# Two transformer layers in split float32: where the MLP stages' weights are split, and when outputs are gated and added

## The chip, the cores and the metric

The kernel runs on one core of one Trainium2 chip. The metric is the device time of one execution in microseconds. The profile is one execution of the same program, taken by the hardware profiler; its times are given from the start of its span.

## What is computed

Two conditioned transformer layers over x of 4 batches x 512 tokens x 288 channels. Cut to what the change touches, a layer ends in

```
xn = ln(x) * (1 + sc_mlp) + sh_mlp            # per batch; sc, sh, g from the condition
layer 0:  x = x + g_mlp * (gelu(xn @ w1 + b1) @ w2 + b2)              # 288 -> 1152 -> 288
layer 1:  cw = softmax of the 2 best of 4 logits (xn @ w_gate), 0 for the others
          x = x + g_mlp * sum over 4 experts e of cw[e] * (gelu(xn @ w1[e] + b1[e]) @ w2[e] + b2[e])
```

Before it each layer has attention with 16 heads of 18 channels. Layer 1 computes all four experts for all tokens.

## The kernel before

Float32 values are multiplied by TensorE as pairs of rounded numbers (type fp32r): hi is the value rounded, lo is the value minus hi. A product is hi·hi + hi·lo + lo·hi. So each operand of a matmul, weights and activations, has to be split by some engine: a copy that rounds (hi), then a subtraction (lo).

The program is a row of blocks: setup, attention 0, `mlp` of layer 0, attention 1, `mlp` of layer 1. In a block every engine has its own list of instructions, executed in the order written, with semaphores between engines (`wait_ge`, `then_inc`). There is no planner: what is written earlier on an engine's list is done earlier, and what stands behind a waiting instruction waits too.

In `mlp` the loop is over experts `e` (one in layer 0, four in layer 1), batches `b` (4), and chunks `c` of the hidden width (9 chunks of 128). `i = e * 4 + b` counts batches of experts. TensorE (`expert`) does for each chunk `up`: 7 matmuls of 512 columns into one of three PSUM banks `ps_h` (line 1607); and, two chunks behind, `down`: 12 matmuls of 288 columns into `ps_y` (line 1621). ACT applies gelu from `ps_h` to `G` (`gelu`, line 1419). DVE splits `G` into `HHI` (cast, line 1522) and `HLO` (subtraction, line 1524) in `split_h`. `G`, `HHI` and `HLO` have three slots.

When all chunks of a batch are down, DVE's `accumulate` does three rows of four instructions: y = ps_y + b2 (line 1533, which frees `ps_y` for the next batch's first `down`), y = y * gates (line 1537), X = X + cw * y (line 1543, or 1548 in layer 0). Only then does it come to the next batch's chunk 0.

During expert 0 the next batch's x is prepared: `statistics` on DVE after chunk 0 (lines 1448 and 1452), four tiny instructions on POOL (`coefficients`, lines 1345 to 1353), `normalise` on ACT after chunk 1 (line 1397), transposes on TensorE at chunks 3 to 5 (line 1578) into the one bank `ps_ln`, `modulate` on DVE from `ps_ln` after chunks 3 to 5 (line 1463), `x_hi` on ACT at chunks 4 to 6 (lines 1403 and 1406), `x_lo` on POOL (line 1372) and `x_lo_rest` on DVE after chunk 7 (line 1469). In layer 1 TensorE then computes the logits (`route_logits`, line 1595), DVE ranks the experts (`rank_experts` after chunk 0, `weigh_experts` after chunk 2), and ACT computes their exp after chunk 1 (line 1412), for which its function table is loaded, and gelu's again after it.

The weights of expert e + 1 lie in the slot of `W1`, `W2` that expert e - 1 used. SP loads them in six pieces into two staging slots `raw`. POOL's `split_piece` does hi (line 1365) and lo (line 1367) of each piece; POOL comes to expert 1's weights when it has done the x of all batches, and to those of expert 2 and 3 when `y_full` says that expert 0 and 1 are through. Layer 0's `mlp` has POOL split the weights of the next attention as well (class `AttentionWeights`, lines 1381, 164, 166, 172), after the x of all batches.

Of the kernel before, what the change touches and what calls it, by code (L numbers as in the profile page):

```python
# [7 lines left out]
ALU = mybir.AluOpType  # L8
# [62 lines left out]
class AttentionWeights:  # L71


    def __init__(self, ctx, sem, sb, L, S):
# [22 lines left out]
        self.lo_step = sem(f"lo_step{l}")  # L97
# [51 lines left out]
    def lo_vector(self, dve, picks):  # L149
        for n, (hi, lo, src, rows) in enumerate(self.pieces()):  # L150
            dve.wait_ge(self.hi_step, n + 1)
            if lo is not None:
                dve.tensor_tensor(lo, src, f(hi), ALU.subtract)
            else:
                for one, its_src in ([(hi[:, :, :, j], src[:, :, :, j]) for j in range(2)]
                                     if len(src.shape) == 4 else [(hi, src)]):
                    dve.scalar_tensor_tensor(out=one, in0=f(one), scalar=picks[0:rows, :], in1=its_src,
                                             op0=ALU.mult, op1=ALU.add)

    def lo_pool(self, pool, picks):  # L160
        for n, (hi, lo, src, rows) in enumerate(self.pieces()):
            pool.wait_ge(self.hi_step, n + 1)
            if lo is not None:
                pool.tensor_tensor(lo, src, f(hi), ALU.subtract).then_inc(self.lo_step, 1)
            else:
                pool.tensor_scalar(hi, f(hi), picks[0:rows, :], 1.0, ALU.mult, ALU.mult
                                   ).then_inc(self.lo_step, 1)
        n_pieces = n + 1
        pool.wait_ge(self.lo_step, n_pieces)
        for hi, lo, src, rows in self.pieces():  # L170
            if lo is None:
                pool.tensor_tensor(hi, f(hi), src, ALU.add)
# [1015 lines left out]

def mlp(nc, sem, sb, pb, L, S, following):
# [7 lines left out]
    with ctx:  # L1197
# [59 lines left out]
        hi_split = s("hi_split")  # L1257
        split_done = s("split_done")
# [16 lines left out]
        PIECE_DMAS = [1, 1, 3, 1, 1, 1]  # L1275

        ahead = AttentionWeights(ctx, sem, sb, following, S) if following else None

# [45 lines left out]
        def piece(e, n):  # L1324

            k, stage = e % n_slots, raw[:, n % 2, :]
            if n < 2:
                hi = W1[k][:, n, :]
                return stage, hi, stage, hi, W1[k][:, 2 + n, :]
            if n == 2:  # L1330
                lo = W1[k][2 * CR:3 * CR, 4, :]
                return stage[0:3 * CR, :], W1[k][0:3 * CR, 4, :], stage[2 * CR:3 * CR, :], lo, lo
            a, z = RUNS[n - 3]
            src = stage[:, 0:C * (z - a)].rearrange("p (k n) -> p k n", n=C)
            hi = W2[k][:, 0, a:z, :]
            return src, hi, src, hi, W2[k][:, 1, a:z, :]
# [3 lines left out]
        def _(pool):  # L1340
# [15 lines left out]
            def split_piece(e, n):  # L1356
                m = (e - 1) * NPIECES + n
                slot, there = arrived(e, n)
                src, hi, lo_src, lo_hi, lo = piece(e, n)
                pool.wait_ge(raw_in[slot], there)  # L1360


                if m:
                    pool.wait_ge(split_done, m)
# [26 lines left out]
        def _(act):  # L1391
# [43 lines left out]
        def _(dve):  # L1435
# [19 lines left out]
            def modulate(b, c):  # L1455
                if b >= 2 and c == 0:
                    dve.wait_ge(xs_lo, 2 * (b - 1))
                    dve.wait_ge(xs_hi, 4 * (b - 1))
                    dve.wait_ge(xs_lo_rest, b - 1)
                rows = (P, P, CR)[c]  # L1460
                dst = xt_rest[:, :] if c == 2 else xt[:, c, :]
                dve.wait_ge(ln_full, ln_use(b, c) + 1)
                dve.tensor_scalar(dst, ps_ln[0:rows, :], modT[0:rows, 3, c, b:b + 1],  # L1463
# [307 lines left out]
```

## Time and profile before

| what | value |
|---|---|
| three runs | 1520.52, 1523.3, 1511.9 us, median 1520.52 |
| the profiled execution | 1520.84 us, span 1518.8 us |
| busy share of the span | TensorE 86%, DVE 55%, ACT 38%, POOL 30% |
| mean granted clock of TensorE | 0.906 |
| HHI_m cast (line 1522), 180 of 128x512 | mean 501 ns |
| HLO_m subtraction (line 1524), 180 of 128x512 | mean 749 ns |
| loads of raw weights (raw_m), 12 of 576 KB | 3.9 us from issue to landing (median) |

The layer 0 MLP lies at 441.7 to 572.4 us of the span, the layer 1 MLP at 963.7 to its end, so together they are about 45% of it. A row of the view by windows gives a stretch from a to b, its length, and for each engine the time it was busy and its number of instructions; then the clock that TensorE was granted, as a share of 2.4 GHz, the share of time that the core's DMA engines were busy, and their rate. "Busy" on TensorE is modelled, since matmuls overlap; an engine's idle time and what ended it are told in other views.

### The profile page before, as it was taken

Reading aid. Unit: us, or ns where it says so; the run is one execution under the profiler, and the core shown is the slowest. Engines: PE = TensorE matmul, PEld = TensorE weight load, DVE = VectorE, ACT = ScalarE, POOL = GpSimd, SP = SyncE. Lnnn points to the kernel's source line nnn. Section 1 sums busy time; section 2 is a strip of 40 time slices with the busy share of each in tenths; the row PEclk is TensorE's granted clock in tenths of the full one; section 3 lists DMA queues with packets and bytes.
Section 4 is the critical chain, followed back from the end, with each engine's and each line's share of the span. In section 5 each row is a group of like instructions: output and inputs, shape, how many; then the busy total and the mean of one; then the engine's idle time right before and its main releaser. Section 6 shows DMA issues by size and latency. Waiting matters only on the chain. (4 is left out here: it accounts for less than half of the span.)

```text
span 1518.8 us, 18949 instructions
## 1 busy us (share of the span) xinstructions
PE 1303.2 (86%) x7033; PEld 906.3 (60%) x7033; DVE 827.7 (55%) x1615; ACT 574.5 (38%) x1097; POOL 454.0 (30%) x437
## 2 busy tenths in 40 slices
PE   6449999889969984599999898799878995999998
PEld 1335445444358873454454443688767985898897
DVE  2426677757425554165666573355765447455445
ACT  2213667656723312136666566233221221212221
POOL 1444345352632333331333346211631005000000
PEclk9665999979999996779999899799898997999999
DMA  6001111111220000011111121100211001000000
GB/s 212 17 24 47 60 42 62 52 38 55 82 63 1 1 1 16 31 50 62 44 52 52 44 95 32 63 1 0 79 32 47 1 1 47 1 0 1 17 16 32
DMA packets 36573, 59.71 MB, mean 39 GB/s; under 512 B 5791, under 2 KB 19604, under 8 KB 36482
## 3 DMA queue, kind: packets, MB, share of 16 engines
q1 hardware_dynamic: 36482, 58.50, 11.6%
q8 instruction: 56, 0.92, 0.2%
q14 instruction: 35, 0.29, 0.1%
HBM read 27.49 MB, written 2.41 MB: 20 GB/s over the span
## 5 line engine op out<-in xcount | busy, mean ns | idle before, releaser
L905 DVE TENSOR_REDUCE neg_max_a<-ps_m 128x1 f32<-128x512 f32 x512 | 329.9, 686 | 219.0 <-PE ps_m L583 218.5
L725 ACT ACTIVATE probs_a<-ps_e 128x512 f32<-128x512 f32 x512 | 272.4, 595 | 115.3 <-PE ps_e L571 114.3
L1419 ACT ACTIVATE G_m<-ps_h,b1T 128x512 f32<-128x512 f32 x180 | 123.1, 688 | 475.2 <-PE ps_h L1607 475.2
L1522 DVE CAST HHI_m<-G_m 128x512 fp32r<-128x512 f32 x180 | 90.2, 501 | 249.7 <-ACT G_m L1419 249.5
L1621 PE MATMUL ps_y<-W,HHI_m 128*128 128x288 f32 x864 | 183.0, 305 | 26.0 <-DVE HLO_m L1524 20.5
L583 PE MATMUL ps_m<-STK 54*128 54x512 f32 x512 | 164.7, 477 | 34.6 <-DMA STK<-src 19.8
L1621 PEld LDWEIGHTS ps_y<-W,HHI_m 128*128 128x128 f32 x864 | 148.1, 196 | 38.0 <-issue 25.3
L571 PE MATMUL ps_e<-STK 55*128 55x512 f32 x512 | 152.2, 500 | 14.5 <-ACT probs_a L725 14.3
L651 PE MATMUL ps_x<-Wqkv,XS 128*128 128x432 f32 (+1 forms) x448 | 122.8, 428 | 28.6 <-POOL XS L1018 22.5
L1607 PE MATMUL ps_h<-XS_m,W 128*128 128x512 f32 (+1 forms) x567 | 141.9, 394 | 0.0
L1524 DVE TENSOR_TENSOR HLO_m<-G_m,HHI_m 128x512 fp32r<-128x512 f32 x180 | 134.8, 749 | 6.2
L1621 PE MATMUL ps_y<-W_m,HHI_m 128*128 128x288 f32 x576 | 117.9, 298 | 16.7 <-DVE HLO_m L1524 16.3
L1621 PE MATMUL ps_y<-W,HLO_m 128*128 128x288 f32 x432 | 130.6, 302 | 0.0
L651 PEld LDWEIGHTS ps_x<-Wqkv,XS 128*128 128x128 f32 (+1 forms) x448 | 97.2, 227 | 51.0 <-POOL XS L1018 24.1
L583 PEld LDWEIGHTS ps_m<-STK 54*128 54x128 f32 x512 | 76.0, 201 | 79.6 <-DVE neg_max_a L905 47.7
L571 PEld LDWEIGHTS ps_e<-STK 55*128 55x128 f32 x512 | 58.2, 187 | 109.0 <-ACT probs_a L725 71.4
L1607 PEld LDWEIGHTS ps_h<-XS_m,W 128*128 128x128 f32 (+1 forms) x567 | 102.9, 188 | 18.6
L1621 PEld LDWEIGHTS ps_y<-W_m,HHI_m 128*128 128x128 f32 x576 | 95.8, 190 | 24.1 <-issue 19.9
L996 POOL TENSOR_SCALAR src<-qkt 72x512 fp32r<-72x512 f32 x64 | 39.3, 614 | 194.5 <-ACT qkt L783 133.3
L1607 PE MATMUL ps_h<-XS_m,W_m 128*128 128x512 f32 (+1 forms) x378 | 94.0, 393 | 0.0
L1621 PE MATMUL ps_y<-W_m,HLO_m 128*128 128x288 f32 x288 | 85.4, 296 | 0.0
L1621 PEld LDWEIGHTS ps_y<-W,HLO_m 128*128 128x128 f32 x432 | 84.5, 196 | 0.0
(180 smaller groups left out, 1705.1 us busy)
## 6 DMA issues: line engine op xcount, KB each, us to landing
STK<-src SPq DMA_DIRECT2D x384, 72.0 KB
raw_m<-in_L_cond_w SPq DMA_DIRECT2D x12, 576.0 KB, 3.9
W_raw<-in_L_cond_w SPq DMA_DIRECT2D x8, 576.0 KB, 5.6
X<-in_x SPq DMA_DIRECT2D x1, 2304.0 KB, 14.8
gates<-mod_rows SPq DMA_DIRECT2D x4, 576.0 KB, 4.0
out<-X SPq DMA_DIRECT2D x4, 576.0 KB, 3.0
wm<-in_L_cond_w_mod SPq DMA_DIRECT2D x1, 1728.0 KB
wm<-in_L_cond_w_adaln SPq DMA_DIRECT2D x1, 1728.0 KB
```

The costliest lines, as they stand in the source:

```text
L571: pe.matmul(ps_e[:, e % E_RING, :], STK[g][rows, 1, pr, P * i:P * i + P], STK[g][rows, 0, pr, :], start=True, stop=True).then_inc(exp_full, 1)
L583: mm = pe.matmul(ps_m[:, jl, :], STK[g][rows, 0, pr, P * i:P * i + P], STK[g][rows, 1, pr, :], start=True, stop=True)
L651: mm = pe.matmul(ps[:, 0:HALF], XS[0:r, x, P * i:P * i + P], Wqkv[0:r, w, HALF * h:HALF * h + HALF], start=(n == 0), stop=(n == len(PAIRS) ...
L725: act.activation(probs[:, tile % 3, pr, jl, :], ps_e[:, e % E_RING, :], ACT.Exp, scale=SCALE).then_inc(exp_done, 1)
L905: dve.reduce_max(neg_max[:, group % 2, jl, pr, i:i + 1], ps_m[:, jl, :], AX, negate=True).then_inc(max_done, 1)
L996: return pool.tensor_scalar(dst, source, 1.0, 1.0, ALU.mult, ALU.mult)
L1419: act.activation(G[:, c % 3, :], ps_h[:, c % 3, :], ACT.Gelu_apprx_tanh, bias=S["b1T"][l][:, NHC * e + c:NHC * e + c + 1]).then_inc(gelu_d ...
L1522: dve.tensor_copy(HHI[:, c % 3, :], G[:, c % 3, :]).then_inc(h_hi, 1)
L1524: dve.tensor_tensor(HLO[:, c % 3, :], G[:, c % 3, :], f(HHI[:, c % 3, :]), ALU.subtract).then_inc(h_lo, 1)
L1607: mm = pe.matmul(ps_h[:, c % 3, :], W1[e % n_slots][0:r, w, P * c:P * c + P], XS[b][0:r, x, :], start=(m == 0), stop=(m == len(PAIRS) - 1))
L1621: mm = pe.matmul(ps_y[:, k, 0:C], h[:, c % 3, cols], w2[:, w, c, :], start=(c == 0 and m == 0), stop=(c == NHC - 1 and m == 2))
```

## The change

Everything is in `mlp` and in `AttentionWeights`.

- POOL no longer splits any weights in `mlp`. ACT does the hi of each piece (`weight_hi`, at chunks 5 to 7), DVE the lo in two halves (`weight_lo`, one half after each of the chunks 6, 7, 8, so 12 halves in 4 batches). The pieces of expert e + 1 are all split during expert e. The next attention's nine pieces are split one per free chunk in layer 0, by ACT and DVE.
- SP's loads wait for `w_lo`; TensorE waits for the W1 pieces of an expert at its start and for all pieces before its first `down`.
- `modulate` moves from DVE to ACT, after the gelu of chunks 4 to 6, ahead of `x_hi`. `normalise` comes after chunk 2 in place of 1, the exp after chunk 5 in place of 1.
- `accumulate` is cut in three: `take` (y = ps_y + b2) stays behind the batch, `gate` comes after chunk 1 of the next batch, `add` after its chunk 2.
- The ranking is cut up and moved: logits taken after chunk 1, compared after 3, ranked after 4, weighed after 6.

```diff
+FREE_CHUNKS = (6, 7, 8)
...
-                        sp.wait_ge(split_done, m - 1)
+                        sp.wait_ge(w_lo, 2 * (m - 1))
...
-            def split_piece(e, n):
-                ...
-                pool.tensor_scalar(hi, src, 1.0, 1.0, ALU.mult, ALU.mult).then_inc(hi_split, 1)
-                pool.wait_ge(hi_split, m + 1)
-                pool.tensor_tensor(lo, lo_src, f(lo_hi), ALU.subtract).then_inc(split_done, 1)
...
-            if ahead:
-                pool.wait_ge(xs_lo, 2 * (B - 1))
-                ahead.arrived(pool)
-                ahead.hi(pool, lambda hi, src: pool.tensor_scalar(hi, src, 1.0, 1.0, ALU.mult, ALU.mult))
-                ahead.lo_pool(pool, S["picks"])
-            for e in range(1, E):
-                if e >= 2:
-                    pool.wait_ge(y_full, (e - 1) * B * TB)
-                for n in range(NPIECES):
-                    split_piece(e, n)
...
+            def modulate(b, c):
+                if b >= 2 and c == 0:
+                    act.wait_ge(xs_lo, 2 * (b - 1))
+                    act.wait_ge(xs_lo_rest, b - 1)
+                rows = (P, P, CR)[c]
+                dst = xt_rest[:, :] if c == 2 else xt[:, c, :]
+                act.wait_ge(ln_full, ln_use(b, c) + 1)
+                act.activation(dst, ps_ln[0:rows, :], ACT.Identity, bias=modT[0:rows, 2, c, b:b + 1],
+                               scale=modT[0:rows, 3, c, b:b + 1]).then_inc(ln_free, 1)
+
+            def weight_hi(e, n):
+                m = (e - 1) * NPIECES + n
+                slot, there = arrived(e, n)
+                hi, src, _ = piece(e, n)
+                act.wait_ge(raw_in[slot], there)
+                act.activation(hi, src, ACT.Copy).then_inc(w_hi, 1)
...
                         gelu(e * B + b, e, c)
-                        if e == 0 and c == 1:
+                        if e == 0 and c == 2 and b + 1 < B:
+                            normalise(b + 1)
+                        if e == 0 and c in (4, 5, 6) and b + 1 < B:
+                            modulate(b + 1, c - 4)
+                            x_hi(b + 1, c - 4)
+                        if e == 0 and c == 5:
                             weights_exp(b)
-                            if b + 1 < B:
-                                normalise(b + 1)
-                        if e == 0 and c in (4, 5, 6) and b + 1 < B:
-                            x_hi(b + 1, c - 4)
+                        if c in FREE_CHUNKS and ahead:
+                            n = 3 * b + c - FREE_CHUNKS[0]
+                            if n < n_ahead:
+                                if n == 0:
+                                    ahead.arrived(act)
+                                ahead.hi_one(act, n)
+                        if e + 1 < E:
+                            for n in range(NPIECES):
+                                if divmod(2 * n, 3) == (b, c + 1 - FREE_CHUNKS[0]):
+                                    weight_hi(e + 1, n)
...
+            def weight_lo(e, k):
+                n, half = divmod(k, 2)
+                lo, src, hi = piece(e, n)[2][half]
+                dve.wait_ge(w_hi, (e - 1) * NPIECES + n + 1)
+                dve.tensor_tensor(lo, src, f(hi), ALU.subtract).then_inc(w_lo, 1)
...
                     for c in range(NHC):
-                        split_h(e * B + b, c)
-                        if e > 0:
-                            continue
-                        if c == 0:
-                            if b + 1 < B:
-                                statistics(b + 1)
-                            if E > 1:
+                        split_h(i, c)
+                        if c == 0 and e == 0 and b + 1 < B:
+                            statistics(b + 1)
+                        if c == 1 and e == 0 and E > 1:
+                            take_logits(b)
+                        if c == 1 and i >= 1:
+                            gate(i - 1)
+                        if c == 2 and i >= 1:
+                            add(i - 1)
+                        if e == 0 and E > 1:
+                            if c == 3:
+                                compare_experts(b)
+                            if c == 4:
                                 rank_experts(b)
-                        if E > 1 and c == 2:
-                            weigh_experts(b)
-                        if c in (3, 4, 5) and b + 1 < B:
-                            modulate(b + 1, c - 3)
-                        if c == 7 and b + 1 < B:
+                            if c == 6:
+                                weigh_experts(b)
+                        if e == 0 and c == 7 and b + 1 < B:
                             x_lo_rest(b + 1)
-                    accumulate(e * B + b, e, b)
+                        if c in FREE_CHUNKS:
+                            n = 3 * b + c - FREE_CHUNKS[0]
+                            if ahead and 1 <= n <= n_ahead:
+                                ahead.lo_one(dve, S["picks"], n - 1)
+                            if e + 1 < E:
+                                weight_lo(e + 1, n)
+                    take(i, e)
+            gate(E * B - 1)
+            add(E * B - 1)
...
+                        if c == 2 and b == 0 and e >= 1:
+                            pe.wait_ge(w_lo, 2 * NPIECES * e)
                         down(i, e, c - 2)
...
-                pe.wait_ge(split_done, e * NPIECES)
+                pe.wait_ge(w_lo, 2 * (NPIECES * (e - 1) + 3))
```

## Rows read from the trace of the kernel before

**Rows 1.** Windows: start:end, length, busy (xinstructions) by engine, clock, DMA.
```profile
472.80:504.70 31.90, 30.45 (x186) 27.36 (x185) 19.08 (x43) 10.45 (x17) 5.36 (x6) 1.00 0.01 1
504.70:543.50 38.80, 32.38 (x185) 29.10 (x185) 26.50 (x43) 10.45 (x17) 23.32 (x28) 0.91 0.00 0
...
1007.50:1047.90 40.40, 37.36 (x213) 33.44 (x213) 22.14 (x68) 13.24 (x20) 4.92 (x6) 0.92 0.00 1
1047.90:1095.50 47.60, 39.80 (x213) 35.63 (x213) 34.10 (x68) 13.24 (x20) 26.29 (x18) 0.86 0.19 55
...
1124.70:1172.10 47.40, 31.14 (x173) 27.87 (x173) 31.80 (x31) 6.20 (x9) 20.85 (x12) 0.82 0.20 63
1172.10:1201.20 29.10, 29.04 (x172) 26.03 (x171) 14.62 (x31) 6.20 (x9) 0.00 (x0) 1.00 0.01 1
...
1259.50:1307.60 48.10, 31.85 (x173) 28.38 (x172) 31.67 (x31) 6.20 (x9) 20.83 (x12) 0.82 0.13 37
```

**Rows 2.** Waits of TensorE in the MLPs (layer 1, then 0): total us, times, longest.
```profile
PE ps_y L1621 <- DVE HLO_m L1524: 36.7, 6, 16.3
PE ps_ln L1595 <- DVE XS_m L1469: 4.8, 1, 4.8
...
PE ps_ln L1578 <- DVE xt_m L1463: 2.5, 3, 0.8
...
PE ps_y L1621 <- DVE XS_m L1469: 5.0, 1, 5.0
...
PE ps_ln L1578 <- ACT xn_m L1397: 3.4, 3, 1.5
```

**Rows 3.** DVE's groups, 1123.6 to 1146, then 1201 to 1230: busy us, mean ns.
```profile
L1537 DVE TENSOR_TENSOR y<-y,gates 128x288 f32<-128x288 f32 x4 | 8.1, 2084 | 0.0
...
L1537 DVE TENSOR_TENSOR y<-y,gates 128x288 f32<-128x288 f32 x4 | 1.6, 450 | 0.0
```

**Rows 4.** Timeline at the start of expert 1: start us, us, what.
```profile
1142.63 2.66 POOL L1367 TENSOR_TENSOR W<-raw_m,W 128x1152 fp32r<-128x1152 f32 x1
...
1142.86 2.98 DVE L1524 TENSOR_TENSOR HLO_m<-G_m,HHI_m 128x512 fp32r<-128x512 f32 x1
```

**Rows 5.** Groups of ACT and DVE by shape, whole span: busy us, mean ns.
```profile
L1397 ACT ACTIVATE xn_m<-X,neg_mean_rstd_m,rstd_m 128x288 f32<-128x288 f32 x24 | 13.1, 615 | 13.8 <-POOL neg_mean_rstd_m L1353 13.8
...
L1412 ACT ACT_TABLE_LOAD x4 | 5.1, 1283 | 0.1
...
L274 ACT ACTIVATE Wqkv<-raw_w_qkv 128x576 fp32r<-128x576 f32 x3 | 1.9, 697 | 0.0
...
L153 DVE TENSOR_TENSOR Wqkv<-raw_w_qkv,Wqkv 128x576 fp32r<-128x576 f32 x3 | 2.1, 754 | 1.8 <-ACT Wqkv L274 1.8
```

**Rows 6.** Timeline of layer 0, batch 1, chunks 0 to 4; four engines.
```profile
474.63 0.69 ACT L1419 ACTIVATE G_m<-ps_h,b1T 128x512 f32<-128x512 f32 x1 [5.71 <-PE ps_h L1607]
...
476.34 0.42 DVE L1522 CAST HHI_m<-G_m 128x512 fp32r<-128x512 f32 x1
...
479.77 0.67 POOL L1347 TENSOR_SCALAR neg_mean_m<-mean_var_m 128x4 f32<-128x4 f32 x1
...
481.86 2.18 ACT L1397 ACTIVATE xn_m<-X,neg_mean_rstd_m,rstd_m 128x288 f32<-128x288 f32 x4 [4.93 <-POOL neg_mean_rstd_m L1353]
...
484.10 0.66 PE L1578 MATMUL ps_ln<-ident,xn_m 128*128 128x128 f32 x4 [1.45 <-ACT xn_m L1397]
...
486.41 0.69 ACT L1419 ACTIVATE G_m<-ps_h,b1T 128x512 f32<-128x512 f32 x1 [1.22 <-PE ps_h L1607]
...
487.80 0.60 PE L1578 MATMUL ps_ln<-ident,xn_m 128*128 128x128 f32 x4
```

**Rows 7.** Windows of the logits: batch 0; batch 1; the stretch behind batch 1's.
```profile
1001.10:1004.20 3.10, 3.10 (x31) 3.10 (x29) 0.52 (x1) 0.00 (x0) 0.00 (x0) 1.00 0.00 0
...
1038.40:1042.40 4.00, 4.00 (x31) 4.00 (x29) 0.52 (x1) 0.00 (x0) 0.00 (x0) 0.78 0.02 4
1042.40:1047.90 5.50, 5.50 (x26) 5.50 (x26) 1.15 (x3) 0.00 (x0) 0.00 (x0) 0.54 0.00 0
```

More of the change, by code:

```diff
@@ L149, in lo_vector, with hi_one, lo_one @@
     def lo_vector(self, dve, picks):
[L150 to L172, printed above, removed]
+        for n, _ in enumerate(self.pieces()):
+            self.lo_one(dve, picks, n)
+    def hi_one(self, act, n):
+        hi, _, src, _ = list(self.pieces())[n]
+        act.activation(hi, src, ACT.Copy).then_inc(self.hi_step, 1)
+    def lo_one(self, dve, picks, n):
+        hi, lo, src, rows = list(self.pieces())[n]
+        dve.wait_ge(self.hi_step, n + 1)
+        if lo is not None:
+            dve.tensor_tensor(lo, src, f(hi), ALU.subtract)
+        else:
+            for one, its_src in ([(hi[:, :, :, j], src[:, :, :, j]) for j in range(2)]
+                                 if len(src.shape) == 4 else [(hi, src)]):
+                dve.scalar_tensor_tensor(out=one, in0=f(one), scalar=picks[0:rows, :], in1=its_src,
+                                         op0=ALU.mult, op1=ALU.add)
 def setup(nc, sem, sb, pb, layers, S):
@@ L1256, in mlp @@
         raw_in = [s("raw_in0"), s("raw_in1")]
-        hi_split = s("hi_split")
-        split_done = s("split_done")
+        w_hi = s("w_hi")
+        w_lo = s("w_lo")
         h_full = s("h_full")
@@ L1275, in mlp @@
         PIECE_DMAS = [1, 1, 3, 1, 1, 1]
+        HALVES = [slice(0, HID // 2), slice(HID // 2, HID)]
         ahead = AttentionWeights(ctx, sem, sb, following, S) if following else None
+        n_ahead = len(list(ahead.pieces())) if ahead else 0
         def arrived(e, n):
@@ L1328, in piece @@
                 hi = W1[k][:, n, :]
-                return stage, hi, stage, hi, W1[k][:, 2 + n, :]
+                halves = [(W1[k][:, 2 + n, z], stage[:, z], hi[:, z]) for z in HALVES]
+                return hi, stage, halves
             if n == 2:
-                lo = W1[k][2 * CR:3 * CR, 4, :]
-                return stage[0:3 * CR, :], W1[k][0:3 * CR, 4, :], stage[2 * CR:3 * CR, :], lo, lo
+                hi, rows = W1[k][0:3 * CR, 4, :], slice(2 * CR, 3 * CR)
+                lo = W1[k][rows, 4, :]
+                return hi, stage[0:3 * CR, :], [(lo[:, z], stage[rows, z], lo[:, z]) for z in HALVES]
             a, z = RUNS[n - 3]
             src = stage[:, 0:C * (z - a)].rearrange("p (k n) -> p k n", n=C)
-            hi = W2[k][:, 0, a:z, :]
-            return src, hi, src, hi, W2[k][:, 1, a:z, :]
+            hi, lo = W2[k][:, 0, a:z, :], W2[k][:, 1, a:z, :]
+            if z - a > 1:
+                mid = (z - a) // 2
+                parts = [(slice(0, mid), slice(None)), (slice(mid, z - a), slice(None))]
+            else:
+                parts = [(slice(0, 1), slice(0, C // 2)), (slice(0, 1), slice(C // 2, C))]
+            return hi, src, [(lo[:, k2, n2], src[:, k2, n2], hi[:, k2, n2]) for k2, n2 in parts]
         @block.gpsimd
@@ L1453, in statistics @@
                 mv.then_inc(mv_done, 1)
[L1455 to L1463, printed above, removed]
-                                  modT[0:rows, 2, c, b:b + 1], ALU.mult, ALU.add
-                                  ).then_inc(ln_free, 1)
             def x_lo_rest(b):
@@ L1470, in x_lo_rest, with take_logits @@
                                   ALU.subtract).then_inc(xs_lo_rest, 1)
-            def rank_experts(b):
+            pairs = [(lo, hi) for hi in range(4) for lo in range(hi)]
+            def take_logits(b):
                 dve.wait_ge(ln_full, ln_use(b, 3) + 1)
@@ L1477, in rank_experts, with compare_experts @@
                                 ).then_inc(ln_free, 1)
+            def compare_experts(b):
                 dve.wait_ge(ln_free, ln_use(b, 3) + 1)
-                pairs = [(lo, hi) for hi in range(4) for lo in range(hi)]
                 for n, (lo, hi) in enumerate(pairs):
@@ L1514, in split_h @@
                 dve.wait_ge(gelu_done, n + 1)
[L1515 to L1521 removed]
+                if c >= 3:
+                    dve.wait_ge(h_used, i * 8 + (c - 2))
+                elif c == 2 and i >= 1:
+                    dve.wait_ge(y_full, i * TB)
+                elif i >= 1:
+                    dve.wait_ge(h_used, i * 8 - (1 - c))
                 dve.tensor_copy(HHI[:, c % 3, :], G[:, c % 3, :]).then_inc(h_hi, 1)
@@ L1534, in accumulate, with gate @@
                                       ).then_inc(y_free, 1)
+            def gate(i):
+                b = i % B
                 for k in range(TB):
```

26 lines of the change are left out of this document (8 added, 18 removed).

## The prediction, made before the changed kernel was run

> **What bounds the kernel now.** The profiled execution took 1520.84 us (1518.8 us span, 2.0 us around it); the median of the three runs is 1520.52 us, so the sum below, made against 1520.84, stands for the median as well. The change touches only the two MLP stages, so I read the profile by stretches: first the windows of single batches, then who waits for whom on TensorE in these stages, then the timeline where it stands still.
>
> The undisturbed pattern is [rows 1], last but one line: one batch of one expert (63 matmuls up, 108 down) takes 29.1 us with TensorE busy from end to end at granted clock 1.00, that is 2.4 GHz. Twenty such batches are run, 4 in layer 0 and 16 in layer 1. Five of them stand out in [rows 1]: layer 0 batch 2 takes 38.8 us where batch 1 takes 31.9; layer 1 expert 0 batches 1 and 2 take 40.4 and 47.6; the first batch of expert 1 takes 47.4 and that of expert 2 48.1. DVE is never full there, and ACT is far from it (10.45 us busy of 38.8). So TensorE bounds the stage, and what can be won is its waiting.
>
> [Rows 2] say for what. In layer 1 it waits 36.7 us for HLO_m (six waits; two are 16.3 us each, one at the start of expert 1 and one at that of expert 2, the other four, 4.1 us, lie in batches 1 and 2 of expert 0), 4.8 us for DVE's part of the x stack, 2.5 us for x to be modulated. In layer 0 it is 5.0 us for the x stack and 3.4 us for the normalised x.
>
> Why is DVE late? [Rows 3]: four gate multiplications of 128x288 take 1.6 us (450 ns each) in a quiet batch, but 8.1 us (2084 ns each) at the start of expert 1. [Rows 4] show what runs beside them: POOL's weight split, whose 128x1152 subtraction lasts from 1142.63 to 1145.29, and DVE's HLO_m subtraction, begun 0.2 us later, that ends 0.55 us after it: 2.98 us for what takes 0.75 in the mean (table above). It stood still while POOL's ran. POOL is released to split by the end of an expert, just when DVE adds up the outputs; the next batch's first chunk is queued behind the eight gatings and additions to X, and TensorE stands for 16.3 us. The first work after that runs at the lower level of the clock, hence the mean 0.82 in [rows 1].
>
> **Part 1: weights split on ACT and DVE.** POOL loses 36 long instructions and the 22 for the next layer's attention. The two starts go back to an undisturbed batch: 47.4 - 29.1 = 18.3 us and 48.1 - 29.1 = 19.0 us. Batch 2 of each expert-0 phase loses its collision: in layer 0 38.8 - 31.9 = 6.9 us, in layer 1 47.6 - 40.4 = 7.2 us. Sum 51.4 us.
>
> What takes their place: per expert, 6 hi copies on ACT, at most twice the 697 ns of the 128x576 copy [rows 5], 1.4 us, I take 1.2; and 12 lo halves on DVE, 0.75 us each by the same shape [rows 5]. They go into free chunks (one chunk is 3.2 us of TensorE, 29.1/9). DVE then carries 0.50 + 0.75 + 0.75 = 2.0 us of 3.2 (the first two are the means of the table), ACT 0.69 + 1.4 = 2.1 us. The cover is that slack, and the split of a chunk is wanted two chunks after its gelu. The last half comes before the final chunks' matmuls are through, so TensorE's new wait for w_lo before the first down matmul of an expert is met at least 5 us early. Were the cover gone, each of the 36 halves would cost up to its 0.75, 27 us. SP now waits for w_lo before a load: by the order of the code a load is released eight chunks, 26 us, before ACT wants the piece, and the loads take 3.9 us (table). Nothing else is queued behind them on SP that anyone waits for, save the outputs of the last expert. Taken at 0. In layer 0 the nine attention pieces (0.7 on ACT, 0.75 to 1.0 on DVE) go the same way, at 0.
>
> **Part 2: gating and addition later.** After the outputs are taken DVE no longer gates (1.6 us, [rows 3]) and adds to X before chunk 0; these come after chunks 1 and 2. In quiet batches TensorE doesn't wait for them, so this gives nothing there. In expert 0 of layer 1 it removes, with the ranking moved to chunks 3 and 4, the four short waits for HLO_m, 4.1 us, and the three for x, 2.5 us [rows 2]. Sum 6.6 us.
>
> **Part 3: the chain to the normalised x.** In layer 0 batch 1 [rows 6]: gelu of chunk 0 ends at 475.32, DVE comes to it at 476.34, POOL's four coefficient instructions follow the statistics, ACT normalises from 481.86, and TensorE starts its transposes at 484.10 after 1.45 us of idle time. With the additions out of the way DVE comes to chunk 0 some 0.95 us earlier, so 0.5 us of the wait remain. But now DVE has copying, gating and subtraction to do while POOL computes coefficients. In [rows 6] one of POOL's tiny instructions (128x4) already takes 0.67 us, longer than DVE's cast of 512 columns (0.42). Delay between 0 and four DVE instructions of 0.5 us, 2.0 us; I take 0.5, because only two of the four fall beside the gating. So 1.0 us of wait per batch: in layer 0 a gain of 0.45 x 2 = 0.9 us, in layer 1 a new wait of 1.0 x 2 = 2.0 us where other stalls had hidden it.
>
> The Trainium skill has the rule behind this (SBUF — State Buffer, "SBUF: two separate sides"): the port pair that DVE and GpSimd share is an exclusive lock for a whole instruction, and a DVE instruction with two SBUF inputs takes it against a GpSimd instruction that reads SBUF. The trace agrees (2084 against 450 ns). It speaks against this change at one place: the modulation, which read PSUM, leaves DVE, and two-input instructions now stand beside POOL. By the rule alone the chain would be late by the full 2.0 us per batch.
>
> **Part 4: modulation on ACT.** 512 columns from PSUM with bias and scale: the normalisation of 288 columns takes 615 ns [rows 5], gelu of 512 columns 0.69 [rows 6]. Bounds 0.69 and 0.615 x 512/288 = 1.09 us; taken 0.8, near gelu, the same shape and source. [Rows 6]: gelu of chunk 4 starts at 486.41, so x is free at 486.41 + 0.69 + 0.8 = 487.90; TensorE wants it at 487.80. So 0.15 us (0 to 0.4) twice per batch, six batches: 1.8 us. In layer 1 ACT has the exp with two table loads of 1.28 us [rows 5] at chunk 5, in every second batch with a weight copy too: gelu 0.69, modulation 0.8, the copy of x at most 0.7, two loads 2.56, the weight copy 1.2, together 6.0 us against a chunk of 3.7 (484.10 to 487.80, with its transposes). It comes 2.3 us late into chunk 6, and DVE's part of the x stack, behind gelu 7, is ready about when TensorE wants it. Bounds 0 and 2.3 us per batch; I take 0.3 x 3 = 0.9.
>
> **Part 5: the logits.** 28 matmuls of four columns. [Rows 7]: in batch 0 they took 3.1 us at 1.00, in batch 1 4.0 us at 0.78 and the 5.5 us behind them ran at 0.54, nearly the lower level of 1.2 GHz. That is about 3.2 us dearer, and batch 2 has the same. Nothing in the change touches it: 0, bounds -6.4 (both clean) and +3.2 (batch 0 falls as well).
>
> **Sum.** 51.4 + 6.6 + 0.9 - 2.0 - 1.8 - 0.9 = 54.2 us; 1520.84 - 54.2 = 1466.6, forecast **1467 us**. Of this, layer 0 gives 6.9, expert 0 of layer 1 10.0, the two expert starts 37.3 us.
>
> **Rivals.**
> - *Logits stay at the full clock* because no idle time precedes them: 1467 - 6.4 = 1460.6, and with part 3's and 4's waits at zero down to 1457. For it: batch 0 was clean. Against: batch 1 was not, with no wait right before its logits. Chance 0.17.
> - *ACT and the POOL chain late*: the 2.3 us of part 4 become a wait in three batches, with about 1.7 us of work at the lower clock each, as behind the 5.0 us wait of layer 0 (6.9 - 5.0 = 1.9): 12 us; 1479, with the chain's other 1.5 us in four batches 1485. For it: little margin at chunk 6. Against: two chunks of slack between a gelu and its use. Chance 0.19.
> - *It doesn't do what it says*: DVE was held up by the weight loads (DMA share 0.20 in the first batch of expert 1) and not by POOL. Then DVE stays slow beside the loads, and only the 6.6 us of part 2 and, since the additions are off the path, half of the 37.3 us are left: 1496. Against: in layer 0 batch 2 the DMA share is 0.00, and DVE is busy for 26.5 us in place of 19.1 all the same [rows 1]. Chance 0.04.
> - *Slower*: with TensorE unpaused the clock that falls in the logits doesn't come back behind 5.5 us but stays low for a whole batch. Three batches at half speed cost 3 x 29.1 = 87 us: 1554. It decides from 54 us of steady work at the lower level. Against: it came back each time, and batches of expert 1 run at 1.00. Chance 0.04.
>
> **Numbers.** The forecast has 0.56 (1462 to 1474). The range 1457 to 1482 takes in the first rival and most of the second; what is left out is some 0.15. A measurement here can tell about 1%, 15 us. Faster by more: 0.56 + 0.17 + 0.19 and half of the third, 0.94; within 1%: the other half, 0.02; slower: 0.04.
>
> **What would show it.** After: the first batches of experts 1 to 3 at 29.1 us and clock 1.00; gate multiplications at 450 ns throughout; no wait for HLO_m over 1 us; a wait of about 1 us for xn_m in batches 1 and 2 of both layers; logits still at or below 0.8 in batches 1 and 2. Wrong would be: waits of TensorE for w_lo or for the halves, waits behind the exp at chunk 6, or gating as slow as before.

## The result and the profile after

The changed kernel takes 1453.8 us in the median of four runs (1449.9 to 1458.6), the kernel before 1519.0 in its four. The ratio is 0.958, with an interval of 0.953 to 0.963. A second set, six runs of the changed kernel and eleven of the one before (e11 below), gave 1450.0 us and a ratio of 0.955 (0.952 to 0.957). Forecast were 1467 us and a range of 1457 to 1482: the direction was right, the gain of 54 us was too small by 11, and the time lies 3 us outside the range.

The page of the changed kernel, its span and part 1:

```profile
span 1450.7 us, 18946 instructions
...
PE 1286.0 (89%) x7033; PEld 894.8 (62%) x7033; DVE 791.7 (55%) x1643; ACT 609.0 (42%) x1142; POOL 371.3 (26%) x379
```

POOL is busy for 83 us less than before, ACT for 35 us more. DVE, which took over half of the splitting, is busy for 36 us *less*: the work that it was given is smaller than the time for which it used to be held up.

The windows of the batches that stood out in [rows 1] (start:end, length, busy and instructions of TensorE, its weight loads, DVE, ACT and POOL; granted clock, DMA share, GB/s). They are layer 0's batch 2; layer 1's expert 0, batches 1 and 2; expert 1's first two batches:

```profile
504.10:535.20 31.10, 30.52 (x184) 27.30 (x184) 18.15 (x43) 13.42 (x23) 4.84 (x6) 1.00 0.00 1
...
994.00:1029.90 35.90, 35.24 (x213) 32.00 (x212) 23.39 (x68) 16.62 (x24) 4.94 (x6) 0.96 0.12 34
1029.90:1067.40 37.50, 36.84 (x212) 33.62 (x212) 22.99 (x67) 17.57 (x25) 4.93 (x6) 0.91 0.02 5
...
1096.60:1125.60 29.00, 29.00 (x172) 26.16 (x172) 16.77 (x34) 8.31 (x11) 0.00 (x0) 1.00 0.06 19
1125.60:1154.50 28.90, 28.90 (x173) 26.17 (x172) 16.91 (x34) 7.26 (x10) 0.00 (x0) 1.00 0.10 27
```

The first batch of expert 1 has fallen from 47.2 us (47.4 in the window of [rows 1]) to 29.0, 18.2 us where 18.3 were forecast. But the batch behind it, which was taken for undisturbed at 29.1 to 29.2 us, takes 28.9 now. Remember that quarter of a microsecond.

Of the waits of TensorE in the MLP stages one kind is left, beside the entry of each stage (view of waits: total us, times, longest):

```profile
PE ps_ln L1612 <- ACT xn_m L1381: 3.3, 6, 0.7
```

All five kinds of [rows 2] but this one have gone (it was in layer 0 alone, 3 times), HLO_m's 36.7 us among them. And DVE's group of gate multiplications in the first batch of expert 1, to be held against [rows 3] (busy us, mean ns):

```profile
L1554 DVE TENSOR_TENSOR y<-y,gates 128x288 f32<-128x288 f32 x4 | 1.6, 450 | 0.0
```

**Where the 65.8 us are.** A batch is measured from its first up matmul to that of the next batch, in the timeline of TensorE, in 1/100 us; the last ends with the last down matmul. "Expert 0" takes in the first logits.

| stage | before | after | gain | forecast |
|---|---|---|---|---|
| layer 0, four batches | 130.8 | 122.8 | 8.0 | 6.9 |
| layer 1, expert 0 with logits | 160.9 | 143.0 | 17.9 | 10.0 |
| first batches of experts 1 and 2 | 95.3 | 58.0 | 37.3 | 37.3 |
| the other ten batches of experts 1 to 3 | 291.7 | 289.1 | 2.6 | 0 |
| MLP stages | 678.8 | 613.0 | 65.8 | 54.2 |

The profiled execution fell by 68.35 us, from 1520.84 to 1452.49. Another 2 lie in layer 1's attention, whose code is the same: 391.2 us before and 389.2 after.

### The profile page after: what moved, and what is told of

Same layout as the page of the kernel before. It is cut to its first block and busy times, and to the rows that moved or that the text cites. A ratio compares the mean times of both kernels' runs of the same rounds, so it can differ in the third digit from the quotient of the medians.

```text
span 1450.7 us, 18946 instructions
## 1 busy us (share of the span) xinstructions
PE 1286.0 (89%) x7033; PEld 894.8 (62%) x7033; DVE 791.7 (55%) x1643; ACT 609.0 (42%) x1142; POOL 371.3 (26%) x379
## 5 line engine op out<-in xcount | busy, mean ns | idle before, releaser
L1528 DVE CAST HHI_m<-G_m 128x512 fp32r<-128x512 f32 x180 | 76.4, 424 | 233.2 <-ACT G_m L1403 230.3
L1655 PE MATMUL ps_y<-W,HHI_m 128*128 128x288 f32 x864 | 178.2, 300 | 0.0
L646 PE MATMUL ps_x<-Wqkv,XS 128*128 128x432 f32 (+1 forms) x448 | 122.8, 428 | 28.4 <-POOL XS L1013 22.5
L1530 DVE TENSOR_TENSOR HLO_m<-G_m,HHI_m 128x512 fp32r<-128x512 f32 x180 | 124.6, 692 | 6.2
```

Of the source, the lines that this page charges most:

```text
L646: mm = pe.matmul(ps[:, 0:HALF], XS[0:r, x, P * i:P * i + P], Wqkv[0:r, w, HALF * h:HALF * h + HALF], start=(n == 0), stop=(n == len(PAIRS) ...
L1528: dve.tensor_copy(HHI[:, c % 3, :], G[:, c % 3, :]).then_inc(h_hi, 1)
L1530: dve.tensor_tensor(HLO[:, c % 3, :], G[:, c % 3, :], f(HHI[:, c % 3, :]), ALU.subtract).then_inc(h_lo, 1)
L1655: mm = pe.matmul(ps_y[:, k, 0:C], h[:, c % 3, cols], w2[:, w, c, :], start=(c == 0 and m == 0), stop=(c == NHC - 1 and m == 2))
```

## The experiments

All of them are compared by the same stages. "Attention" is the unchanged stretch between the two MLP stages. Times are medians, over as many runs as stand behind them; the stages are those of one profiled execution each.

| kernel | time, us (runs) | layer 0 | expert 0 | experts 1 to 3 | MLP stages | attention |
|---|---|---|---|---|---|---|
| before | 1519.0 (4) | 130.8 | 160.9 | 387.0 | 678.8 | 391.2 |
| after | 1453.8 (4) | 122.8 | 143.0 | 347.1 | 613.0 | 389.2 |
| e1, splits alone | 1460.0 (4) | 125.5 | 151.3 | 350.3 | 627.1 | 383.0 |
| e2, order alone | 1496.8 (4) | 129.8 | 150.9 | 374.3 | 655.0 | 393.0 |
| e3, tiny splits on POOL | 1472.1 (2) | 133.3 | 149.8 | 351.2 | 634.3 | 393.1 |
| e4, additions early | 1455.9 (2) | 124.8 | 147.5 | 350.1 | 622.4 | 383.7 |
| e5, modulation on DVE | 1456.5 (1) | 123.7 | 140.6 | 347.2 | 611.5 | 392.4 |
| e6, statistics first | 1446.5 (1) | 120.6 | 143.1 | 347.2 | 610.8 | 388.0 |
| e7, logits spread | 1450.1 (1) | 124.5 | 138.7 | 347.1 | 610.3 | 387.5 |
| e8, both | 1450.7 (1) | 120.5 | 137.7 | 347.1 | 605.3 | 392.2 |
| e9, both, and up steps first | 1444.7 (6) | 122.8 | 140.0 | 347.2 | 609.9 | 389.2 |
| e10, exp twice | 1453.6 (1) | 122.8 | 144.6 | 347.1 | 614.5 | 389.2 |
| e11, after once more | 1450.0 (6) | 122.8 | 143.3 | 347.1 | 613.2 | 389.1 |

### e1 to e4: POOL, the loads, and the order

e1 is the changed kernel with the order of the kernel before, and with the modulation back on DVE. Its diff against the changed kernel, in part:

```diff
-                        if c == 1 and i >= 1:
-                            gate(i - 1)
-                        if c == 2 and i >= 1:
-                            add(i - 1)
...
+                            if c == 0:
+                                take_logits(b)
+                                compare_experts(b)
+                                rank_experts(b)
+                            if c == 2:
+                                weigh_experts(b)
+                        if e == 0 and c in (3, 4, 5) and b + 1 < B:
+                            modulate(b + 1, c - 3)
...
                     take(i, e)
+                    gate(i)
+                    add(i)
```

> The splits alone: weights split on ACT and DVE as in the changed kernel, but modulation on DVE, gating and addition ahead of chunk 0, ranking after chunk 0 as before. Theory (POOL's long instructions hold DVE up): all four collisions go, 18.3 + 19.0 + 6.9 + 7.2 = 51 us, time 1468 us; later batches stay at 29.15 us. Rival (the weight loads hold DVE up): loads still come, DVE instructions of 2 us appear beside them, time above 1495 us.

Measured: 1460.0 us, ratio 0.964 (0.960 to 0.967), MLP stages 51.7 us shorter. Part 1 had 51.4 us, but its terms are not met as closely as their sum. Layer 0 gives 5.3 us where 6.9 were taken (its first batch takes 32.7 us in place of 31.1, at a lower clock), expert 0 gives 9.7 for 7.2, and experts 1 to 3 give 36.7 for 37.3. The last 8 us down to 1460 are for the greater part attention, 383.0 us in this profile. Batches of experts 1 to 3 are at 29.13 to 29.17 us, the first of an expert at 29.27. The waits for HLO_m and xt_m in expert 0 are still there, as they were in [rows 2]:

```profile
PE ps_y L1652 <- DVE HLO_m L1531: 3.8, 4, 1.6
PE ps_ln L1609 <- DVE xt_m L1465: 2.5, 3, 0.9
```

e2 is the other half: the kernel before, with the order of the changed kernel.

```diff
-                    accumulate(e * B + b, e, b)
+                        if c == 1 and i >= 1:
+                            gate(i - 1)
+                        if c == 2 and i >= 1:
+                            add(i - 1)
...
+                    take(i, e)
...
-                        if e == 0 and c == 1:
-                            weights_exp(b)
-                            if b + 1 < B:
-                                normalise(b + 1)
+                        if e == 0 and c == 2 and b + 1 < B:
+                            normalise(b + 1)
+                        if e == 0 and c == 5:
+                            weights_exp(b)
```

> The order alone: gating and addition after chunks 1 and 2, ranking, exp and normalisation later as in the changed kernel, but POOL splits the weights and DVE modulates. Theory: POOL still takes 20.9 us at the start of experts 2 and 3's splits and DVE gets one instruction through per POOL instruction, so part of the 16.3 us waits stays (5 to 10 us each); short waits go, and quiet batches get 0.25 us shorter (28.9 in place of 29.15), since the additions did hold up the first down matmul a little. Time 1490 to 1500 us. Rival (the additions were what was late, POOL only made them visible): both starts at 29 us, time under 1475 us.

Measured: 1496.8 us, ratio 0.986 (0.982 to 0.990), MLP stages 23.7 us shorter. DVE's timeline at the start of expert 1 in this kernel (start us, us, what):

```profile
1119.95 1.53 DVE L1530 TENSOR_TENSOR HLO_m<-G_m,HHI_m 128x512 fp32r<-128x512 f32 x1
1121.41 2.88 DVE L1528 CAST HHI_m<-G_m 128x512 fp32r<-128x512 f32 x1
...
1125.78 8.34 DVE L1546 TENSOR_TENSOR y<-y,gates 128x288 f32<-128x288 f32 x4
```

POOL holds it up just as before, but now TensorE has chunks 0 and 1 to work on before it needs chunk 2, which stands behind the gating: its longest wait is 8.4 us in place of 16.3, and the batch takes 42.4 us in place of 47.2. The undisturbed batches take 28.88 or 28.89 us, with POOL splitting weights elsewhere: the quarter of a microsecond belongs to the order, not to POOL. The two halves of the change would give 51.7 + 23.7 = 75.4 us if they were added, and together they give 65.8: the order hides a part of the stalls that the splits remove.

e3 leaves POOL's split of expert weights where it is, with two columns of work; experts 1 to 3 multiply by expert 0's weights.

```diff
-                pool.tensor_scalar(hi, src, 1.0, 1.0, ALU.mult, ALU.mult).then_inc(hi_split, 1)
+                two = raw[:, n % 2, 0:2]
+                pool.tensor_scalar(tiny[:, 0:2], two, 1.0, 1.0, ALU.mult, ALU.mult).then_inc(hi_split, 1)
                 pool.wait_ge(hi_split, m + 1)
-                pool.tensor_tensor(lo, lo_src, f(lo_hi), ALU.subtract).then_inc(split_done, 1)
+                pool.tensor_tensor(tiny[:, 2:4], two, f(tiny[:, 0:2]), ALU.subtract).then_inc(split_done, 1)
```

> The kernel before, but POOL's twelve-instruction split of an expert's weights works on two columns in place of up to 1152 (all experts then multiply by expert 0's weights); all loads of weights come as before. Theory: layer 1's three collisions vanish, 18.3 + 19.0 + 7.2 = 44.5 us, time about 1475 us; layer 0's batch 2 stays at 38.8 us. Rival (loads): nothing changes, 1519 us.

Measured: 1472.1 us, ratio 0.971 (0.966 to 0.976), MLP stages 44.4 us shorter where 44.5 was expected. Here too the terms are further off than the sum: expert 0 gives 11.1 us where 7.2 was taken, experts 1 to 3 give 35.8 for 37.3, and layer 0 is 2.4 us longer, with its long batch 2 kept (39.7 us). The loads of the weights are all there. DVE's groups where expert 1 runs:

```profile
L1545 DVE SCALAR_TENSOR_TENSOR X<-y,cw_m,X 128x288 f32<-128x288 f32 x4 | 1.8, 510 | 0.0
...
L1539 DVE TENSOR_TENSOR y<-y,gates 128x288 f32<-128x288 f32 x4 | 1.6, 451 | 0.0
```

So POOL's long instructions held DVE up and the loads did not. This is what the Trainium skill says (SBUF — State Buffer, "SBUF: two separate sides"): DMA and engines do not contend there, and among the engines only the port pair that DVE and GpSimd (POOL) share makes one wait for another, since it is locked for a whole instruction. These traces agree: 451 ns a gate multiplication with the loads alone, 2084 ns with POOL's long splits.

e4 takes the changed kernel and puts `gate(i)` and `add(i)` back behind `take(i, e)`, nothing else.

> The changed kernel with gating and addition back ahead of the next batch's chunk 0, nothing else. Theory: in quiet batches the first down matmul waits about 0.1 to 0.25 us for HLO_m again, 29.15 us per batch in place of 28.9, that is 3 to 4 us over 15 batches; the wait for xn_m in layer 0 grows from 0.6 to 1.5 us; time 1457 to 1460 us. Rival (additions ahead cost nothing, the shorter batches come from somewhere else, the freed POOL for one): batches stay at 28.9 us, 1454 us.

Measured: 1455.9 us, MLP stages 9.4 us longer than in the changed kernel. Experts 1 to 3 take 350.1 us in place of 347.1, that is a quarter of a microsecond for each of twelve batches. Why, is seen in the kernel before. DVE and TensorE at the start of a batch of expert 1 that counted as undisturbed:

```profile
1204.38 0.51 DVE L1543 SCALAR_TENSOR_TENSOR X<-y,cw_m,X 128x288 f32<-128x288 f32 x1
1204.81 0.41 DVE L1522 CAST HHI_m<-G_m 128x512 fp32r<-128x512 f32 x1
1205.26 0.69 DVE L1524 TENSOR_TENSOR HLO_m<-G_m,HHI_m 128x512 fp32r<-128x512 f32 x1
...
1206.10 0.51 PE L1621 MATMUL ps_y<-W_m,HHI_m 128*128 128x288 f32 x2
```

The additions end at 1204.9, HLO_m at 1205.95, and the first down matmul starts at 1206.10, 5.06 us after the batch's first up matmul at 1201.04. In the changed kernel it is 4.84 us (1125.44 to 1130.28), with HLO_m ready at 1129.13, more than a microsecond early. The idle time was 0.08 us a batch and the rest a slower restart, so the view of waits had nothing to show.

The other 6.4 us of e4 were more than I had expected: the wait for xn_m is 1.5 to 1.6 us again in batches 1 and 2 of both layers (some 3.6 us together). In the remaining 2.8 us TensorE is busy: expert 0 has 144.2 us of busy time where the changed kernel has 141.4, at a mean clock of 0.92 in place of 0.94. The next experiments are about these stretches of low clock.

### e5 to e9: what is left of the costs, and the clock

e5 puts `modulate` back on DVE in the changed kernel, at chunks 3 to 5.

> The changed kernel with the modulation back on DVE, after its splits of chunks 3 to 5; nothing else. Theory (modulation on ACT costs TensorE about 0.1 us before the second and third transposes, no more): batches 0 to 2 of both expert-0 phases get 0.2 to 0.3 us shorter in layer 0 (31.2 to 31.0), about the same in layer 1. Rival (moving modulation off DVE is what made expert 0 of layer 1 quick): waits for xt_m of 0.8 us come back in three batches of layer 1 and the batches are 1 to 3 us longer.

Measured: 1456.5 us in its one run, MLP stages 611.5 us. Batches 1 and 2 of layer 0 take 30.97 and 30.95 us in place of 31.20 and 31.19: modulation on ACT *costs* 0.23 us a batch there. The waits for xt_m did not come back. They are in e1 and not in e2 or e5, all three with the modulation on DVE, so it is the later order that removed them; which of the moved instructions did it was not tried one by one. So moving the modulation gave nothing here; the rival has fallen.

e6 moves DVE's statistics of the next batch ahead of its split of chunk 0.

```diff
-                        split_h(i, c)
                         if c == 0 and e == 0 and b + 1 < B:
                             statistics(b + 1)
+                        split_h(i, c)
```

> The changed kernel with DVE's statistics of the next batch ahead of its split of chunk 0 (into the 1.9 us in which it waits for the first gelu). Theory: the wait for xn_m of 0.6 us goes in batches 1 and 2 of both layers, batches of layer 0 from 31.2 to 30.6 us, 2.4 us in all. Rival (ACT's other work sets the time of the normalised x): waits stay.

Measured: all six waits for xn_m are gone, layer 0 takes 120.6 us in place of 122.8. Expert 0 of layer 1 has not gained: its waits are gone as well, but TensorE is busy for 143.1 us in place of 141.4, at a mean clock of 0.92 in place of 0.94.

e7 issues the logits' 28 matmuls of batches 1 to 3 in four groups of seven.

```diff
                     stack_ready(b)
-                    route_logits(b)
+                    route_logits(b, [0])
...
                 down(i, e, NHC - 2)
+                if between is not None:
+                    route_logits(b + 1, [1])
                 down(i, e, NHC - 1)
+                if between is not None:
+                    route_logits(b + 1, [2])
...
+                    if e == 0 and b >= 1 and c == 0:
+                        route_logits(b, [3])
```

> The changed kernel with the 28 logit matmuls of batches 1 to 3 issued in four groups of seven, one behind each of the last three down steps and one behind the next batch's first up step. Theory (a stretch of 3 us of four-column matmuls is what lets the granted clock fall behind it): the clock stays at 1.00 and expert 0's batches of layer 1 take 34.3 us in place of 35.9 to 37.5, 3 to 5 us in all. Rival (the clock falls by chance or by what came earlier): dips stay in the same stretch, time unchanged.

e8 is e6 and e7 together.

> Statistics first and logits spread, together. Theory: both gains add, MLP stages 5 to 7 us shorter than in the changed kernel, about 1447 us. Rival: no change beyond the scatter.

To read these, the clock has to be followed. In e11, which is the changed kernel again, the windows of each batch's logits and of the stretch behind them (the column after the POOL count is the granted clock, a share of 2.4 GHz):

```profile
988.60:991.70 3.10, 3.10 (x31) 3.10 (x29) 2.14 (x4) 0.00 (x0) 0.00 (x0) 1.00 0.51 141
991.70:997.00 5.30, 5.30 (x29) 5.22 (x29) 1.42 (x4) 0.00 (x0) 0.00 (x0) 0.68 0.01 1
1024.60:1027.70 3.10, 3.10 (x31) 3.10 (x29) 2.32 (x4) 0.00 (x0) 0.00 (x0) 1.00 0.05 12
1027.70:1031.00 3.30, 3.30 (x27) 3.30 (x27) 1.03 (x3) 0.00 (x0) 0.00 (x0) 1.00 0.60 179
1059.10:1062.20 3.10, 3.10 (x31) 3.10 (x29) 2.10 (x4) 0.00 (x0) 0.00 (x0) 1.00 0.17 48
1062.20:1067.00 4.80, 4.80 (x26) 4.80 (x26) 1.37 (x3) 0.00 (x0) 0.00 (x0) 0.64 0.02 3
```

The clock falls to its lower level of 1.2 GHz for a part of the stretch behind the logits of two batches, and not behind the third. Which batches are hit changes from run to run, and the same 24 down matmuls behind the logits take 3.3 or 4.7 us and more. In e5 only the first batch was hit, in e4 all three. With the logits spread, the same region in e8:

```profile
991.00:1001.00 10.00, 10.00 (x74) 9.56 (x73) 7.34 (x20) 1.22 (x2) 1.31 (x3) 1.00 0.16 44
1025.00:1036.00 11.00, 11.00 (x77) 10.28 (x76) 7.61 (x19) 1.25 (x3) 1.69 (x4) 1.00 0.27 80
1059.00:1070.00 11.00, 11.00 (x75) 10.23 (x74) 5.43 (x11) 1.38 (x2) 0.00 (x0) 1.00 0.06 15
```

In e7 as in e8 the clock stays at 1.00 behind all three, and expert 0 of layer 1 takes 138.7 and 137.7 us, less than in any run with the logits in one piece. e9 below has the same spread logits, and the clock stays at 1.00 behind all three there too: nine of nine. With the logits in one piece it fell in 17 of 28 cases (batches 1 to 3 of ten profiles, without two where it was low already behind a wait). What TensorE did before the clock fell is then shown: a stretch of 3 us of four-column matmuls in one piece. Why it falls behind some of them only was not settled.

e9 adds to e8 that layer 1's MLP begins with up steps, the first batch's logits in two groups behind them.

> Statistics first, logits of batches 1 to 3 spread, and layer 1 now starts with up steps: batch 0's 28 logit matmuls come in two groups of 14 behind its first two up steps. Theory: the clock, granted in full at the start of layer 0's MLP where up steps come first (5.1 us for 21), is granted in full here too, so logits and first ups take 8 us in place of 12 to 14; MLP stages about 603 to 605 us against 613 in the changed kernel, time 1443 to 1447 us. Rival (the start of the stage is slow whatever comes first): as with both earlier edits, 1447 us.

The rival holds on the start of the stage:

```profile
955.50:970.60 15.10, 15.04 (x49) 13.07 (x50) 4.33 (x13) 2.66 (x3) 1.63 (x4) 0.50 0.46 157
```

Here the clock is at its lower level for the first 15 us, with up steps first as well. In time e9 was still the best kernel: 1444.7 us over six runs (1442.0 to 1451.6), ratio 0.952 (0.949 to 0.954), beside 1450.0 us for the changed kernel on the same chip. The two intervals overlap a little, so the 5 us are likely and not certain. The profiled execution of e9 was the slowest of its six, and its stages look no better than e8's: layer 0's first batch took 33.0 us there where e8's took 30.7.

### e10 and e11: ACT's margin, and the scatter

e10 lets ACT do a second exp with its two table loads behind chunk 4, into a tile that nobody reads.

> The changed kernel with a second exp with its two table loads on ACT, behind chunk 4 (about 2.8 us more work for ACT in chunks 4 and 5 of each batch of layer 1's expert 0); nothing else. Theory (ACT has at least 3 us of slack there, so that the rival of the prediction with ACT late was far from deciding): batches of layer 1's expert 0 grow by less than 1 us each, through the modulation of the second part that now comes late. Rival (margin at chunk 6 is small): each of three or four batches grows by 2.5 us and more, with waits for XS_m or HLO_m.

Measured: waits in layer 1's MLP beside its entry:

```profile
PE ps_ln L1616 <- ACT xt_m L1417: 3.0, 3, 1.0
PE ps_ln L1616 <- ACT xn_m L1382: 1.6, 3, 0.7
```

2.8 us more for ACT cost TensorE 1.0 us per batch, and through the modulation, not at chunk 6. No wait for XS_m or HLO_m appears. So the margin there was at least the 1.8 us by which ACT came later than TensorE did (2.8 less 1.0); the sum had 0.3 us of wait per batch there.

> The changed kernel itself once more, beside the others on one chip. Theory: the MLP stages take 613 us, 2 us more or less by the clock behind the logits, and the attention of layer 1, which no run changes, again lies somewhere in 383 to 393 us: the scatter of single runs, 1450 to 1458 us, comes from there. Rival: attention stays at 389 us and the MLP stages scatter.

The changed kernel again: MLP stages 613.2 us (613.0 in the first profile), attention 389.1 (389.2). So theory and rival are both only half right: in two profiles of one kernel both stretches agree to 0.2 us, though the clock was low in other places (the first logits took 5.96 us in place of 4.51, batch 1 took 34.4 us in place of 35.9). It is between kernels that the unchanged attention moves, from 383.0 to 393.1 us. The windows of this stretch in e1 and in e3 show where the 10.1 us are:

```profile
565.70:948.70 383.00, 313.63 (x1678) 164.23 (x1677) 207.37 (x385) 197.44 (x408) 152.63 (x151) 0.90 0.14 47
...
569.50:962.60 393.10, 323.46 (x1677) 167.84 (x1677) 207.48 (x385) 197.37 (x408) 152.30 (x151) 0.88 0.13 46
```

TensorE is busy for 9.8 us more with the same matmuls, at a mean clock of 0.88 in place of 0.90; the other engines' busy times are the same. So it is the clock that moves the attention. What decides it in this stretch was not tried.

## The prediction, step by step

**What bounds the stage, and part 1.** The mechanism is right: POOL's long instructions were the cause (e3). The two expert starts gave 37.3 of 37.3 us, of which e1 alone has 36.7. That the totals of e1 (51.7 for 51.4) and e3 (44.4 for 44.5) come so close is in part luck: single terms were off by up to 3.9 us, and the errors, mostly of the clock, cancelled. ACT's copy of 1152 columns takes 1.16 us (taken 1.2), DVE's half 0.75 us, and the weights' new waits held nobody up.

**Part 2 failed at a sentence**: "In quiet batches TensorE doesn't wait for them, so this gives nothing there." The additions did hold up the first down matmul of these batches, by 0.24 us. In experts 1 to 3 this is 2.6 us of the change's gain (e4, over twelve batches: 3.0). The view of waits was read as if what it does not list were nothing; the timeline of one such batch, DVE beside TensorE, would have shown HLO_m ready only 0.15 us before its matmul. The 6.6 us of short waits did go.

**Part 3 was mis-sized.** POOL's chain was to be 0.5 us later and 1.0 us of wait to stay in batches 1 and 2; measured were 0.6 us in layer 0 and 0.7 in layer 1. DVE did come to chunk 0 the 0.95 us earlier that was taken (475.39 in place of 476.34), and what was wrong is the delay of the chain, 0.1 us where 0.5 was taken. The four POOL instructions take 2.48 us from 478.50 to 480.98, and took 2.39 before (479.44 to 481.83):

```profile
478.50 0.27 POOL L1352 TENSOR_SCALAR var_eps_m<-mean_var_m 128x4 f32<-128x4 f32 x1 [17.06 <-DVE mean_var_m L1465]
478.83 0.67 POOL L1354 TENSOR_SCALAR neg_mean_m<-mean_var_m 128x4 f32<-128x4 f32 x1
479.59 1.10 POOL L1357 TENSOR_TENSOR rstd_m<-var_eps_m,neg_half 128x4 f32<-128x4 f32 x1
480.77 0.21 POOL L1360 TENSOR_TENSOR neg_mean_rstd_m<-neg_mean_m,rstd_m 128x4 f32<-128x4 f32 x1
```

The lock was applied as if every POOL instruction met a DVE instruction at its start. That holds for the long ones. The short ones took as long as before, one of them 0.67 us in both kernels, and neither the full 2.0 us nor the 0.5 came.

**Part 4**: modulation 0.77 us, taken 0.8. The Trainium skill gives for an ACTIVATE 186 ns + 0.833 ns a column, and 93 ns for each pointer operand (ScalarE: Activation LUTs, "What ACT_TABLE_LOAD costs"); an estimate from it for 512 columns with bias and scale is 0.80 us, and this trace, 0.77, agrees. The cost per batch was 0.23 us in layer 0 (e5) where 0.3 was taken; in layer 1 the clock hides it. The 0.3 us behind the exp did not come, and the rival with ACT late was far off (e10).

Parts 3 and 4 together had been put at a net loss of 3.8 us. Measured: waits for xn_m in layer 0 from 3.4 to 1.7 us, new ones in layer 1 of 1.6, modulation 6 x 0.23 = 1.4 (if it costs the same in layer 1): a loss of 1.3. That is 2.5 us of the miss.

**Part 5** took 0 for the logits, and the clock is the largest part of the miss. In the two profiles compared, low clock at the start of layer 1's MLP gave 2.4 us back (first logits 5.97 to 4.51, first three up steps 7.88 to 6.93) and the stretches of the logits of batches 1 and 2 gave 1.8 us beyond what the sum had for the collision: 4.2 us. The windows of the whole of expert 0, before and after, give the clock's share without going by single stretches:

```profile
963.70:1124.70 161.00, 149.09 (x833) 133.74 (x834) 91.91 (x247) 49.86 (x73) 36.10 (x30) 0.90 0.11 34
...
953.40:1096.40 143.00, 141.36 (x832) 128.32 (x833) 83.41 (x250) 62.35 (x88) 14.76 (x18) 0.94 0.12 37
```

TensorE's idle time fell by 10.2 us (160.9 - 149.1 = 11.8 to 143.0 - 141.4 = 1.6), and its busy time, for the same work, by 7.7, as the mean clock rose from 0.90 to 0.94. The sum had 7.6 us of idle time and, within the 7.2 us of the collision (of which 4.8 was the wait), 2.4 us of clock. So the clock was missed by 5.3 us. How much of that the change brought is not shown, since the kernel before has one profile only: without the collision, the kernels with logits in one piece are busy for 139.2 (e5) to 144.7 us (e1) in this stage, and e11 gets its 143.3 us from other batches than the changed kernel's first profile. The forecast sign, logits at or below 0.8 in batches 1 and 2, was missed too: they ran at 1.00 and 0.89, and the fall came mostly behind them.

The miss of 11.6 us is then: 2.6 in the ten quiet batches (part 2), 1.1 in layer 0 (parts 3 and 4), and in expert 0 of layer 1 2.6 of idle time, of which parts 3 and 4 are 1.5 and 1.1 was not followed, and 5.3 of clock.

**The range.** Its lower end, 1457, was meant as the forecast less clean logits and less every small new cost. By the prediction's own bounds that is less: 6.4 us of logits, 2.0 of part 3 with no delay in the chain, 1.8 and 0.9 of part 4 make 1467 - 11.1 = 1455.9. It had no room for a *gain* in quiet batches (2.6 us), for a faster start of the stage (2.4), or for the unchanged attention, which moves by 10 us between kernels and moved by 2 here. The first two together are more than the missing 3 us. Apart from the logits, each bound was built from waits that the profile lists.

## What to carry to other kernels

Here a long POOL instruction beside DVE's work was paid for by DVE (2084 ns for a 450 ns instruction), so what counted was not how idle POOL is but what DVE has to do in those microseconds; giving the same work to ACT and DVE, in pieces that fit between the steps of TensorE's rhythm, was nearly free. When work is moved out from ahead of a step that feeds TensorE, look at a quiet period in the timeline, both engines side by side, and read the distance between ready and needed: the 0.08 us of idle time of such a period is in no list of waits, and yet each period was 0.24 us longer. And measure stages inside the profile where a change is a few microseconds, and read busy and idle time of TensorE apart: here the code that nobody touched moved by ten, nearly all of it busy time at a lower clock.

## What had not been expected of the hardware

- Behind 28 matmuls of four columns (3.1 us) the granted clock falls to its lower level (means of 0.50 to 0.68 over the 3 to 6 us behind them), in some batches and not in others of the same execution, 17 of 28 in all; with groups of seven between normal steps it stayed at 1.00 in all nine cases seen (e7, e8 and e9).
- Layer 1's MLP, after a pause of 3.6 us, was at the lower clock for a large part of its first 15 us in every profile (means of 0.50 to 0.77, 0.50 in e9), also when the first matmuls are wide. Layer 0's starts after the same pause with 21 up matmuls in 5.1 us at full clock in some runs; in others its first batch takes 32.7 to 33.0 us in place of 31.4.
- Layer 1's attention, the same code each time, took from 383.0 to 393.1 us between kernels, and 389.2 and 389.1 us in two executions of one kernel. Between the two ends, 9.8 of the 10.1 us are busy time of TensorE, at a mean clock of 0.88 against 0.90.
